# Transformer layer with 4-bit MLP weights: two first batches per weight chunk, one-pass gelu at the start, attention 32 steps behind, three gate banks and one mixed bank

## What was changed

The first 32 steps take batches 0 and 1 in turn, two steps of each for every weight chunk (`STEP`), so a chunk is due every four slots; unpacking is spread over the four, and the lo piece of the weights moves from GpSimd to VectorE. In these steps the gelu is one ScalarE activation, and ScalarE also makes the hi piece of the product (before, it did so for the first 16 steps). Attention starts at slot 32 and its 256 heads are laid out evenly over slots 32 to 247, so about every fifth slot has two. The down sums of batch 1 go to the bank `r_ps`, which attention does not use yet. Gate and up have three banks, `m0` and `m1` become one bank `m`, and `chain`, `inter` and `ffn` have three buffers. The transposed tokens `xT` have three, the input tokens two. Chunk 0 is loaded by the queue of the sync engine, and the clearing of `v_pad` moves from VectorE to GpSimd.

```diff
-LAG, LATE = 5, 3
-TWICE = (17, 21, 25, 29, 33, 241, 243, 245, 247, 249)
+STEP = [(n % 4 // 2, n // 4 * 2 + n % 2) for n in range(2 * STEPS)] + [divmod(n, STEPS) for n in range(2 * STEPS, STEPS * B)]
-    return [n for n in range(LAG, STEPS * B) for _ in range(1 + (n in TWICE))][:STEPS * B]
+LAG, END = 32, 247
+START = [round(LAG + h * (END - LAG) / (STEPS * B - 1)) for h in range(STEPS * B)]
+LATENT = [START[STEPS * b] - 14 for b in range(B)]
...
-        gu = [bank("gu0"), bank("gu1")]
+        gu = [bank("gu0"), bank("gu1"), bank("gu2")]
...
-        m0 = bank("m0")
-        m1 = bank("m1")
+        m = bank("m")
...
             load_tokens(0)
+            load_chunk(0)
+            load_tokens(1)
+            load_chunk(1)
+            load_chunk(2)
...
+            def gelus(n):
+                act.wait_ge(gu_done, n + 1)
+                nc.scalar.activation(chain[:, n % 3, :], gu[n % 3][:, 0:S], ACT.Gelu_apprx_tanh, scale=MLP_DOWN).then_inc(gelu_first, 1)
...
-                if n < STEPS * B:
+                if n < 2 * STEPS:
+                    gelus(n)
+                elif n < STEPS * B:
                     squares(n)
...
-                if 0 < n <= STEPS:
+                if 0 < n <= 2 * STEPS:
                     intermediate_hi(n - 1)
-                if n < STEPS * B:
+                if 2 * STEPS <= n < STEPS * B:
                     tanhs(n)
...
+            def weights_lo(c):
+                dve.wait_ge(w_hi_done, c + 1)
+                nc.vector.tensor_tensor(w_lo[:, c].rearrange("p a m n -> p (a m n)"),
...
+                if c < CHUNKS:
+                    if n % 4 == 0:
+                        shifted(c)
+                    if n % 4 == 1:
+                        valued(c)
+                    if n % 4 == 2:
+                        scaled(c)
...
+                if n % 4 == 3 and c < CHUNKS:
+                    weights_lo(c)
...
             def gate_up(n):
-                b, i = divmod(n, STEPS)
+                b, i = STEP[n]
                 if i == 0:
                     pe.wait_ge(x_split, b + 1)
-                if b == 0:
+                if b < 2:
                     pe.wait_ge(w_ready, i // 2 + 1)
-                if n > 1:
-                    pe.wait_ge(inter_done, n - 1)
+                if n > 2:
+                    pe.wait_ge(inter_done, n - 2)
...
+                sums = r_ps if b == 1 else acc
```

More of the change, by code:

```diff
@@ L64, in column_of, with token_slots @@
     return 8 * half + 2 * (slot % 4) + slot // 4
-LAG, LATE = 5, 3
-TWICE = (17, 21, 25, 29, 33, 241, 243, 245, 247, 249)
+STEP = [(n % 4 // 2, n // 4 * 2 + n % 2) for n in range(2 * STEPS)] + [divmod(n, STEPS) for n in range(2 * STEPS, STEPS * B)]
 SLOTS = STEPS * B + 6
-def starts():
-    return [n for n in range(LAG, STEPS * B) for _ in range(1 + (n in TWICE))][:STEPS * B]
-START = starts()
+LAG, END = 32, 247
+START = [round(LAG + h * (END - LAG) / (STEPS * B - 1)) for h in range(STEPS * B)]
+LATENT = [START[STEPS * b] - 14 for b in range(B)]
+QUERIES, KEYS, VALUES = 2, 5, 7
+def token_slots():
+    slots = [-1, 1, 15]
+    for b in range(3, B):
+        first = max(STEPS * (b - 2) + 2, slots[-1] + 2)
+        slots.append(min(l + VALUES + 4 for l in LATENT if l + VALUES + 4 >= first))
+    return slots
+TOKENS = token_slots()
 def heads_of(n):
@@ L89, in last_head, with used, last_step @@
     return START[STEPS * b + STEPS - 1]
+def used(slots, n):
+    return sum(s < n for s in slots)
+def last_step(b):
+    return max(n for n in range(STEPS * B) if STEP[n][0] == b)
 def layer(nc, x, wq, wkv, wk, wv, wo, packed, scales, out):
@@ L146, in layer @@
         o_lo = sb("o_lo", [P, 2, S], F16)
-        chain = sb("chain", [P, 2, S])
-        inter = sb("inter", [P, 2, S])
+        chain = sb("chain", [P, 3, S])
+        inter = sb("inter", [P, 3, S])
         i_hi = sb("i_hi", [P, 4, S], F16)
         i_lo = sb("i_lo", [P, 4, S], F16)
-        ffn = sb("ffn", [P, TT * D])
+        ffn = sb("ffn", [P, 3, TT * D])
         o_sb = sb("o_sb", [P, TT * D])
@@ L280, in slot @@
                         transpose_pair(h // 2)
[L281 to L301, removed]
+                if n in (4, 7, 11):
+                    load_chunk({4: 5, 7: 6, 11: 7}[n])
+                for b in range(B):
+                    if b > 1 and n == TOKENS[b - 2] + 2:
+                        load_tokens(b)
+                    if n == {0: 24, 1: 33, 2: 40}.get(b, STEPS * b + 3):
+                        load_residual(b)
+                    if n == LATENT[b] + QUERIES + 3:
+                        store_queries(b)
+                    if n == LATENT[b] + KEYS + 2:
+                        store_keys(b)
+                    if n == LATENT[b] + QUERIES + 5:
+                        load_queries(b)
+                    if n == LATENT[b] + KEYS + 4:
+                        load_keys(b)
+                    if b < B - 1 and n == last_head(b) + 13:
+                        store_out(b)
             load_tokens(0)
+            load_chunk(0)
+            load_tokens(1)
+            load_chunk(1)
+            load_chunk(2)
             sp.dma_start(aw[:, A_WKV:A_WK].rearrange("p (t c n) -> p t c n", t=KT, c=2),
@@ L380, in slot @@
             def slot(n):
-                b, i = divmod(n, STEPS)
                 for h in heads_of(n - 1):
                     pieces_lo(h)
[L384 to L388, removed]
+                for b in range(B):
+                    if n == last_head(b) + 2:
+                        widen(b)
+                    if n == last_head(b) + (6 if b == B - 1 else 7):
+                        attention_lo(b)
                 if 0 < n <= STEPS * B:
                     intermediate_lo(n - 1)
[L391 to L401, removed]
+                for b in range(2, B):
+                    if n == TOKENS[b] - 2:
+                        inverse_deviation(b)
+                        norm_tokens(b, 0)
+                    if n == TOKENS[b] - 1:
+                        norm_tokens(b, 1)
             nc.gpsimd.memset(zero[:, :], 0.0).then_inc(zero_ready, 1)
@@ L420, in _ @@
             norm_tokens(0, 1)
[L421 to L422 removed]
+            nc.gpsimd.memset(v_pad[:, :, :, :, :, :].rearrange("p c a t h d -> p (c a t h d)").bitcast(F32), 0.0).then_inc(padded, 1)
+            inverse_deviation(1)
+            norm_tokens(1, 0)
+            norm_tokens(1, 1)
             for n in range(SLOTS):
@@ L515, in intermediate_hi @@
                 act.wait_ge(inter_done, n + 1)
-                nc.scalar.activation(i_hi[:, n % 4, :], inter[:, n % 2, :], ACT.Copy).then_inc(i_hi_first, 1)
+                nc.scalar.activation(i_hi[:, n % 4, :], inter[:, n % 3, :], ACT.Copy).then_inc(i_hi_first, 1)
             def slot(n):
[L519 to L538, removed]
+                for b in range(B):
+                    if n == last_head(b) + 4:
+                        keep_spread(b)
+                    if n == last_head(b) + (6 if b == B - 1 else 7):
+                        attention_hi(b)
+                    if b > 0 and n == TOKENS[b] + 1:
+                        tokens_hi(b)
+                    if n == LATENT[b] + 1:
+                        latent_hi(b)
+                    if n == LATENT[b] + QUERIES + 2:
+                        queries_hi(b)
+                    if n == LATENT[b] + KEYS + 1:
+                        keys_hi(b)
+                    if n in (LATENT[b] + VALUES + 1, LATENT[b] + VALUES + 2):
+                        values_hi(b, n - LATENT[b] - VALUES - 1)
                 heads = heads_of(n)
@@ L552, in slot @@
                     pieces_hi(h)
-                if b == 0 and i % 2 == 1 and i // 2 + 2 < CHUNKS:
-                    weights_hi(i // 2 + 2)
-                if n == STEPS - 2:
+                if n % 4 == 2 and n // 4 + 2 < CHUNKS:
+                    weights_hi(n // 4 + 2)
+                if n == 4:
+                    weights_of_attention(0, 2, 0, A_WK)
+                if n == 5:
+                    weights_of_attention(1, 2, A_WK, A_WO)
+                if n == 24:
                     weights_of_attention(2, 1, A_WO, A_END)
-            nc.scalar.dma_start(pk[:, 0, :], packed[:, 0, :]).then_inc(pk_loaded[0], 16)
-            nc.scalar.dma_start(sc[:, 0, :], scales[:, 0:1, :].to_broadcast([P // 16, 16, 3 * S])).then_inc(pk_loaded[0], 16)
             act.wait_ge(zero_ready, 1)
@@ L671, in add_ffn @@
             def add_ffn(b):
-                dve.wait_ge(down_done, STEPS * (b + 1))
+                dve.wait_ge(down_done, last_step(b) + 1)
                 dve.wait_ge(res_loaded, 16 * (b + 1))
-                if b > 0:
-                    dve.wait_ge(out_ready, b)
-                nc.vector.scalar_tensor_tensor(out=ffn[:, :], in0=acc[:, :], scalar=MLP_DOWN,
+                if b > 2:
+                    dve.wait_ge(out_ready, b - 2)
+                sums = r_ps if b == 1 else acc
+                nc.vector.scalar_tensor_tensor(out=ffn[:, b % 3, :], in0=sums[:, :], scalar=MLP_DOWN,
```

(156 more changed lines are left out.)

149 lines of the change are left out of this document (68 added, 81 removed).

## What the kernel has to compute

```python
# x: (16, 256, 256); 16 heads of 16; latent 64; MLP 2048 wide, 4-bit weights with a scale per 32
xn = _layernorm(x)
# attention: q = xn @ Wq; kv = xn @ Wkv; k = kv @ Wk; v = kv @ Wv
mask = (ki <= qi) & ((qi - ki < 128) | (ki < 16))
attn = softmax(where(mask, q k^T * hd**-0.5, min))
att = (attn @ v).reshape(B, S, D) @ Wo
# MLP: Wg, Wu, Wd are unpacked from 4-bit codes and multiplied by their scales
gelu = tanh(0.79788 * (gate + 0.044715 * gate**3)) * gate * 0.5 + gate * 0.5
ffn = (gelu * up) @ Wd.T
return x + att + ffn
```

## Baseline

| what | before |
|---|---|
| median of 3 runs | 770.1 us |
| the profiled execution's own time | 771.75 us |
| its span in the profile | 769.9 us |
| busy: PE (TensorE matmul) | 706.3 us, 92% |
| busy: DVE (VectorE) | 642.1 us, 83% |
| busy: ACT (ScalarE) | 608.3 us, 79% |
| busy: POOL (GpSimd) | 487.6 us, 63% |
| chain that ended last | DVE 42%, ACT 24%, issue 15%, PE 7%, DMA 5%, POOL 4% |

### Profiler output for the unedited kernel

How to read it: one execution, slowest core, us unless ns; L and a number is a source line. 1 busy time by engine, 2 the same in 40 slices (tenths; PEclk the granted TensorE clock), 3 DMA queues, 4 the chain that set the end, 5 groups by cost and what they waited for, 6 DMA issues and landing times.

```text
span 769.9 us, 21614 instructions
## 1 busy us (share of the span) xinstructions
PE 706.3 (92%) x7392; PEld 588.4 (76%) x7392; DVE 642.1 (83%) x2325; ACT 608.3 (79%) x1952; POOL 487.6 (63%) x612
## 2 busy tenths in 40 slices
PE   2476789899999999999999999999999999999877
PEld 1354567788888888888888888888888878888666
DVE  4898787888888888888888888888888888888876
ACT  5256788787888888888888888888888888888882
POOL 3188776665667666666667666666667666666663
PEclk9678899999999999999999999999999999999999
DMA  6741485659576776859676775868676685858543
GB/s 180 209 151 22 106 175 128 142 112 193 104 170 127 126 156 101 183 111 192 106 170 126 133 150 95 188 111 192 104 176 121 129 149 102 187 97 193 97 76 69
DMA packets 247537, 105.07 MB, mean 136 GB/s; under 512 B 203780, under 2 KB 241156, under 8 KB 247428
## 3 DMA queue, kind: packets, MB, share of 16 engines
q1 hardware_dynamic: 247148, 102.92, 65.1%
q10 hardware_dynamic: 280, 0.79, 0.4%
HBM read 32.37 MB, written 20.97 MB: 69 GB/s over the span
## 4 chain that ended last, share of the span: by engine, by line
DVE 42%; ACT 24%; issue 15%; PE 7%; DMA 5%; POOL 4%; SPq 2%; DVEq 0%; ACTq 0%; POOLq 0%
DVE chain L729 11%; ACT chain L509 11%; DVE chain L723 10%; ACT probs L491 8%; DVE inter L737 6%; DVE i_hi L744 4%; DMA pT<-p_pieces 4%; PE gu L833 3%; ACT chain L504 3%; DVE nmax L716 2%; DVE probs L716 2%; PE acc L833 2%; POOL i_lo L356 2%; DMA sc<-scales 1%; DVE moved L591 1%
## 5 line engine op out<-in xcount | busy, mean ns | idle before, releaser
L356 POOL TENSOR_TENSOR i_lo<-inter,i_hi 128x256 f16<-128x256 f32 x256 | 178.6, 698 | 243.5 <-DVE i_hi L744 224.5
L833 PE MATMUL gu<-xT_hi,w_hi 128*128 128x256 f16 x1024 | 282.9, 276 | 13.8 <-POOL w_lo L333 7.8
L491 ACT ACTIVATE probs<-probs,nmax 128x128 f32<-128x128 f32 (+1 forms) x512 | 229.5, 448 | 73.6 <-DVE nmax L716 73.2
L833 PE MATMUL gu<-xT_lo,w_hi 128*128 128x256 f16 x1024 | 282.6, 276 | 0.0
L833 PE MATMUL gu<-xT_hi,w_lo 128*128 128x256 f16 x1024 | 282.5, 276 | 0.0
L363 POOL TENSOR_TENSOR p_pieces<-probs,p_pieces 128x384 f16<-128x384 f32 x256 | 237.1, 926 | 10.7 <-ACT p_pieces L430 10.7
L716 DVE CUSTOM_DVE_ANT_0 probs<-sc_ps,mask 128x128 f32<-128x128 f32 (+1 forms) x512 | 178.6, 350 | 10.4 <-PE sc_ps L833 6.7
L729 DVE SCALAR_TENSOR_TENSOR chain<-chain,gu 128x256 f32<-128x256 f32 x256 | 107.6, 421 | 59.6 <-ACT chain L509 58.1
L833 PE MATMUL acc<-w_hi,i_hi 128*128 128x256 f16 x512 | 141.3, 276 | 9.8 <-POOL i_lo L356 9.0
L509 ACT ACTIVATE chain<-chain 128x256 f32<-128x256 f32 x256 | 106.5, 416 | 44.9 <-DVE chain L723 36.5
L833 PE MATMUL acc<-w_lo,i_hi 128*128 128x256 f16 x512 | 140.7, 275 | 0.0
(11 more groups left out here) (79 smaller groups left out, 909.7 us busy)
## 6 DMA issues: line engine op xcount, KB each, us to landing
q_rows<-q_pieces SPq DMA_DIRECT2D x16, 512.0 KB, 3.5
k_rows<-k_pieces SPq DMA_DIRECT2D x32, 256.0 KB, 3.5
q_stack<-q_rows SPq DMA_DIRECT2D x16, 512.0 KB, 5.2
k_stack<-k_rows SPq DMA_DIRECT2D x32, 256.0 KB, 5.6
x_in<-x SPq DMA_DIRECT2D x16, 256.0 KB, 3.4
x_res<-x SPq DMA_DIRECT2D x16, 256.0 KB, 3.2
out<-o_sb SPq DMA_DIRECT2D x15, 256.0 KB, 3.6
pk<-packed SPq DMA_DIRECT2D x7, 384.0 KB
```

Of the source, the lines that this page charges most:

```text
L356: nc.gpsimd.tensor_tensor(i_lo[:, n % 4, :], inter[:, n % 2, :], i_hi[:, n % 4, :], ALU.subtract).then_inc(i_split, 1)
L491: op = nc.scalar.activation(probs[:, h % 4, c0:c1], probs[:, h % 4, c0:c1], ACT.Exp, bias=nmax[:, h % 2, t:t + 1], scale=-1.0, accum_out=r ...
L833: op = nc.tensor.matmul(out_, w, m, start=begin and j == 0, stop=end and j == len(terms) - 1, skip_group_check=loose)
```

## Forecast, written ahead of the run

The prediction took TensorE to bound the middle and VectorE's unpacking of weights the start. It summed 770 - 32 (start) + 7 (two-head slots) = 745 us, between 732 and 763.

## Timing with the edit

The edit cost 2.9% of the run time.

The kernel after takes 792.6 us (median, 792.23 to 793.6) against 770.2 us before: a ratio of 1.029, with a 95% interval of 1.0276 to 1.0311. It is slower by 22.4 us. The profiled execution spans 790.4 us, against 769.9 us.

What follows compares the result with a forecast made beforehand.

Steps and rivals of the forecast that it cites:

- TensorE bounds the middle: From 400 to 500 us TensorE is busy 99.12 of 100 us, so a step of 28.9 matmuls takes about 2.7 us.
- the start gives back 30 to 34 us: Between 25 and 120 us, of roughly 40 us lost, 30 to 34 us were expected back.
- the first 25 us: The kernel's opening, with the first gate matmul at 24.8 us, was expected to stay about as it is.
- the dense heads: Later, two heads in some 40 slots cost 5 to 10 us; three gate banks let TensorE mostly ride over this.
- the terms of the sum: Whole kernel: 770 us before, less 32 at the start, plus 7 given back later, making 745 us.
- the 7 us: The amount added for time given back later in two-head slots, from an allowance of 5 to 10 us.
- the strongest way to slower: Throughout, dense heads cost about 1 us in each of 40 two-head slots, giving about 780 us; slower had chance 0.09.

## Review

### Why the prediction was wrong

The change makes the kernel slower because it moves the start of attention from slot 5 to slot 32 and so has to fit 256 heads into 216 slots. Some 40 slots get two heads, and such a slot is limited by the single PSUM bank that holds the scores: TensorE may write the next scores only when VectorE has read the bank to the end for the maximum. A slot with two heads lasts 4.35 us where one with one head lasts 2.80 (from the first gate matmul of a step to that of the next), with TensorE idle for 0.97 us. Two runs show it. The kernel before with 39 more slots of two heads, each paid for by a slot with none, took 812.0 us instead of 770.8, with the same work and the same average load. And with a second score bank the slots of two heads in the changed kernel fell from 4.35 to 3.20 us, and its time from 792.6 to 780.2.

The bank is held so long because VectorE reads it in between its other work, and the second head's maximum last of all in a slot. With the second head's scores put later in TensorE's order the bank stood free for 0.66 us in such a slot, and the slot still took 4.34 us.

**That TensorE bounds the middle, at 2.7 us a step: right.** The slots 36 to 235 of the kernel before take 2.709 us, with 0.02 us idle.

**That the start gives back 30 to 34 us: right in the sum, and in part by luck.** Step 32, the first of batch 2, begins 46.9 us earlier, but with 31 heads fewer done. The work of a second head in a slot is about 0.44 us (3.20 us for a two-head slot with two score banks, less 2.76 for a slot in the changed kernel with one head each), so by this estimate 31 heads are some 14 us that only moved, and some 33 us are a gain. Of these, 7.3 us came before the first gate matmul, which now runs at 17.5 us instead of 24.8, with the 22 projection matmuls of batch 0 that stood ahead of it moved to later; the prediction had the first 25 us stay about as they are. From there to step 32 the gain is about 26 us.

**That the dense heads cost 5 to 10 us, because TensorE with three gate banks mostly rides over them: this step failed.** In slots 36 to 235 the change loses 74.8 us, of which 37 times (4.350 - 2.709), or 60.7 us, lie in the slots with two heads and 163 times (2.796 - 2.709), or 14.2 us, in the others. About 16 us of the former (37 times 0.44) are work that was moved there. The rest, about 44 us, is the wait at the score bank: counted between the starts of matmuls, beyond the 0.11 us at which they follow one another, the scores of these slots wait 44.2 us. (The trace lists 35.8 us as idle, since it shows the matmul before as 0.27 us long.)

Of the 14.2 us in the other slots, some 8 us also appear with one head to every slot (2.761 us instead of 2.709), so they belong to the rest of the change. In the terms of the sum, the 7 us measured about 53: 73.9 us lost from step 32 to 236, less 6.5 won at the end and 14 of moved work.

The third gate bank was taken for the buffer that hides the wait, but the wait is not at that bank: with two gate banks in place of three the changed kernel takes 791.8 us, no more than its 792.6. The price stood in the trace of the kernel before, and the prediction did not read it: its four two-head slots from 17 to 29 take 4.35 us on average (3.57 to 5.11) with 0.92 us idle, and 11.1 of its 16.6 us of scores waiting for a maximum belong to its ten two-head slots.

**That the strongest way to slower was two-head slots at about 1 us each, and 780 us: right in place and nearly in size, wrong in mechanism and far too low in chance, 0.09.** The prediction put the cost to ScalarE's load, which was to go to about 90% in the middle; from 400 to 500 us ScalarE is busy 84.11 of 100 us, as before (83.94). The load is not what acts first: a run at unchanged load paid 1.06 us for each pair. With a second score bank the two-head slots fell to 3.20 us, but the time only to 780.2 us, still 1.1% above the kernel before, as one-head slots rose to 2.98 us; with down moved a slot later as well, the wait merely moved from down to gate, at 780.8 us. So taking the bank out of the way wins 12.4 of the 22.4 us by which the kernel is slower, and what then remains fits the exchange between VectorE and ScalarE, each 84% busy and waiting for the other: the mean slot is 3.02 us there, where one head to a slot needs 2.76. What is shown of this second limit is that it does not follow the place of down, and that VectorE and ScalarE wait for each other and hardly for TensorE; which of their waits sets it stays open.

**What the sum left out is that delayed heads must be paid for somewhere.** With one head to a slot the changed kernel begins the last step at 715.3 us, 44.7 us ahead of the kernel before, and then needs 78.6 us to the end, where the kernel before needs 9.9: 32 heads alone cost more than the lead, and that one run took 795.7 us.

### What to carry to other kernels

When a change thins out one stage by moving work into another, price the other stage from slots of the old trace that already carry the denser load; here ten of them were there, at 4.2 us on average instead of 2.71. For each buffer that has a single copy, add up the turns that one slot would need (written, read to the end, free again): here two turns of about 2 us made a slot of 4.35 us although no engine was full, and moving the producer's part later did not shorten it, because the consumer still read the buffer last in its slot. When a wait has been taken away, look at the slots beside it before counting the gain, since two in-order engines that hand work back and forth can hold a pace while each is only 84% busy.

### What the runs showed of the hardware

In the kernel before, one unpacking pass of VectorE over 1,536 uint16 took 3.86 us where the median of the eight was 1.10. GpSimd was making the lo piece of a weight chunk from 28.12 us on for 3.09 us, and the pass began at 28.16 us and ended 0.81 us after it. In the kernel after, where VectorE makes that lo piece itself in 1.76 us, the longest of the eight passes takes 0.96 us. The tile of the unpacked values in the kernel before (min/median/max in ns, first and last start):

```profile
L600 DVE TENSOR_SCALAR value<-moved x8: 959/1098/3861, 10.1 to 76.8; 128x1536 uint16<-128x1536 uint16 x8
```

The timelines of GpSimd and of VectorE there (start, length):

```profile
28.12 3.09 POOL L333 TENSOR_TENSOR w_lo<-wf,w_hi 128x1536 f16<-128x1536 f32 x1 [9.87 <-ACT w_hi L430]
```

```profile
28.16 3.86 DVE L600 TENSOR_SCALAR value<-moved 128x1536 uint16<-128x1536 uint16 x1
```

And the tile in the kernel after:

```profile
L602 DVE TENSOR_SCALAR value<-moved x8: 943/952/961, 11.2 to 76.2; 128x1536 uint16<-128x1536 uint16 x8
```

The Trainium skill, on the page "SBUF — State Buffer", section "Who interferes with whom", says that a VectorE `tensor_scalar` in a two-port mode and a GpSimd instruction share a port pair, and that the one issued second blocks until the first is done. The trace agrees: the pass ended 0.81 us after GpSimd's work did, and alone, in the kernel after, it takes 0.95 us. Which mode the pass ran in, no run shows.

The granted clock was 0.66 from 20 to 40 us and 0.83 from 40 to 100 us before, and after the change 0.83 from 20 to 40 us and 1.00 from there to 775 us; these are means over the stretch of the levels 1.2 and 2.4 GHz. TensorE was busy 17.39 of 20 us from 40 to 60 us after, against 14.20 before.
